# Layer 1 of a gated cross-attention kernel: routing and slot scatters inside the attention's loop, the shared expert as 32 tiles among the experts

## The chip, the cores and the metric

One NeuronCore of a Trainium2 chip runs the whole kernel. The metric is the time of one execution on the device in microseconds. It has five engines with queues of their own, each strictly in order: TensorE (PE; its weight loads are shown as PEld), VectorE (DVE), ScalarE (ACT), GpSimd (POOL) and SyncE (SP, which here only starts transfers). They wait for each other on semaphores.

## What is computed

Four layers, each a gated cross-attention and a gated feed-forward part, on `x` of 16 batches of 256 tokens with 256 features, all in float32. The change touches layer 1:

```
x = x + tanh(g_xattn[1]) * xattn(layernorm(x), ctx)      # 16 heads of 64, 256 keys a batch
h = layernorm(x)                                          # 4096 tokens
top 8 of softmax(h @ router.T) over 64 experts, weights normalised to sum 1
slot of a (token, expert) pair = its count among the expert's tokens so far; only the first 128 count
routed = sum over slots of weight * (silu(xb @ w_gate) * (xb @ w_up)) @ w_down      # 64 x 128 slots
shared = silu(h @ sg) * (h @ su) @ ws_down                # every token, hidden size 192
x = x + tanh(g_ffn[1]) * (routed + shared)
```

## The kernel before

`x` stays in SBUF for the whole kernel, as 32 tiles of 128 tokens (two a batch). The stages run one after the other. Between two stages all engines meet, and POOL clears all semaphores (`zero_semaphores`).

**Attention of layer 1** (`attention_stage`, L53, with the parts that `cross_wide`, L896, hands in). The loop runs over 16 batches, two to a turn of the hardware loop, with the first and the last batch written out. In a batch, 16 slots, one a head. In slot h TensorE does scores of two heads ahead (L376, in even slots), probabilities times values (L411, in odd slots), the transposes of head h's probabilities (L389) and then the slot's job. VectorE does the row maximum of head h+2 (L481), the division of head h+1 (L211, L215), copies out of the value bank (L225) and its share of the job. ScalarE does exponentials (L1055), copies of transposed probabilities (L314) and its share of the job. The jobs are the thirteen projections of the next batch (`plan`, "pro": keys, values, the turned rows `h`, queries) and the two output rows of the batch before ("epi", L1025 and L1034). All jobs share one PSUM bank, `work`: each must be copied out before the next may fill it (`job_before`). `plan` and `epi_slots` say in which slot each stands; slot 14 has none. POOL computes the reciprocal deviations of the norms (`rstds`) and adds a bias to `x`. At the stage's start SP fills the DRAM buffers `x_slots` and `y_sums` with empty rows.

**Routing stage** (`routed_experts`, first block, L1690 to L1930). Once per batch: normalise (L1792 to L1803), turn, router logits (L1898), softmax and top 8 (L1813 to L1826), `hit` and `member` (which token has which expert, L1834, L1839), the count of earlier tokens as matmuls (L1914 to L1919), the slot numbers (L1850 to L1867), and 16 indirect DMAs on POOL that scatter 128 rows each into `x_slots` (L1746). A row holds the 256 features, the 64 weights and the token's number. Beside it the shared expert for the batch (L1906, L1883, L1845, L1926, added to `x` in L541). Two row buffers alternate.

**Experts** (second block, L1931 on). 64 tiles, one an expert. SP loads the expert's weights (576 KB) and its 128 rows of `x_slots` (168 KB) four tiles ahead. TensorE turns the rows (L1986), VectorE copies them (L2072), TensorE makes gate and up (L2000), ScalarE the silu (L2030), VectorE the product (L2083), TensorE the output (L2010), ScalarE scales it (L2043), and POOL adds it to `y_sums` by an indirect DMA (L2057). A last block adds `y_sums` to `x` (L2105 to L2120).

## Time and profile before

| | |
|---|---|
| Median of 3 runs | 5569.3 us (5567.3 to 5570.24) |
| The profiled execution | 5569.27 us, its span 5567.4 us, mean TensorE clock 0.871 |
| TensorE, VectorE, ScalarE, POOL busy | 75%, 54%, 37%, 22% of the span |
| Attention of layer 1, its loop | 844 us |
| Routing stage | 389 us |
| Experts, to the start of the last block | 242 us |
| DMA | mean 55 GB/s over the span; 246 GB/s in the experts |

Busy time of an engine over the whole span says little here, because the stages have different bounds. The reader should look at the stretches of a stage first (busy time of each engine in it, the granted clock of TensorE as a part of full speed, the busy share of the DMA engines), and then at the timeline at its edges. In a timeline a row is one instruction, or some in a row of the same kind: start, length, engine, line, what it writes and reads, how many; in square brackets the time for which the engine sat idle ahead of it and what ended that.

### The profile page before, as it was taken

To read this page: it belongs to the slowest core of one execution; us is meant where nothing else is said; L and a number is where in the kernel's file an instruction comes from. 1 tells how busy PE (TensorE), PEld (TensorE's weight loads), DVE (VectorE), ACT (ScalarE), POOL (GpSimd) and SP (SyncE) were. 2 spreads that over 40 slices of the span, in tenths; PEclk is the share of its full clock that TensorE was granted. 3 is DMA by queue.
4 is the path that set the end of the run, shared out by engine and by line. 5 is a ranking of instruction groups with operands and counts; after the bars stand their busy time and mean duration, and the time that the engine had idled before them with its cause. 6 is when DMAs were issued, how large, how long until landed. Compare 5 with 4: busy or idle time off the path is not lost. (4 is left out here: it accounts for less than half of the span.)

```text
span 5567.4 us, 84574 instructions
## 1 busy us (share of the span) xinstructions
PE 4159.7 (75%) x24604; PEld 2860.6 (51%) x24605; DVE 3005.4 (54%) x8503; ACT 2084.0 (37%) x4708; POOL 1228.4 (22%) x1617
## 2 busy tenths in 40 slices
PE   5776488819928999997555827778969999986606
PEld 3554255506715777775435714555646666653305
DVE  5665677613444555555652257773225565655586
ACT  3776143402204555553111203343124444442371
POOL 3442121140040000001775513231100000000061
PEclk8999688859969999998777958898989999997858
DMA  5442422131225000000105944441000000000001
GB/s 122 92 86 57 110 48 48 33 137 60 64 74 178 7 4 6 4 4 30 51 5 155 253 118 84 82 82 34 0 27 7 4 6 4 6 38 10 0 0 60
DMA packets 216339, 304.60 MB, mean 55 GB/s; under 512 B 37911, under 2 KB 173423, under 8 KB 207922
## 3 DMA queue, kind: packets, MB, share of 16 engines
q1 hardware_dynamic: 178098, 256.49, 17.7%
q0 software_dynamic: 27648, 36.18, 2.7%
q10 hardware_dynamic: 10368, 9.44, 0.5%
q8 instruction: 79, 1.29, 0.1%
q14 instruction: 146, 1.20, 0.1%
HBM read 190.74 MB, written 138.94 MB: 59 GB/s over the span
## 5 line engine op out<-in xcount | busy, mean ns | idle before, releaser
L481 DVE TENSOR_REDUCE L1nmax<-L1score 128x2 f32<-128x512 f32 x256 | 174.8, 683 | 233.7 <-PE L1score L376 233.7
L1746 POOL DMA_INDIRECT x_slots<-L1fh,L1fslot_of x256 | 256.0, 1000 | 79.3 <-issue 79.0
L1047 DVE TENSOR_REDUCE L3nmax<-L3score 128x1 f32<-128x512 f32 x256 | 173.9, 680 | 164.2 <-PE L3score L373 164.2
L314 ACT COPY L3pT<-L3ptp 128x512 f32<-128x512 f32 x256 | 150.2, 587 | 281.8 <-PE L3ptp L389 281.7
L1632 PE MATMUL L3fb<-L3fdownT,x 128*128 128x256 f32 x384 | 87.4, 388 | 217.9 <-DVE x L1600 217.6
L1055 ACT ACTIVATE L1prob<-L1score,L1nmax 128x256 f32<-128x256 f32 x512 | 239.7, 479 | 13.7 <-issue 7.5
L2392 DVE CUSTOM_DVE_ANT_0 L0masked<-L0score,L0maskrows 128x256 f32<-128x256 f32 x512 | 192.0, 419 | 77.8 <-issue 74.9
L2397 DVE TENSOR_REDUCE L2nmax<-L2score 128x2 f32<-128x512 f32 x256 | 171.8, 685 | 95.9 <-PE L2score L2585 94.9
L489 PE MATMUL L1work<-L1stream,L1wkv 128*128 128x256 f32 x512 | 125.2, 388 | 125.4 <-DMA L1stream<-in_ctxT 123.1
L2507 ACT ACTIVATE L0fprobT<-L0ftscore 128x512 f32<-128x512 f32 x256 | 147.5, 602 | 170.9 <-PE L0ftscore L2602 169.3
L2397 DVE TENSOR_REDUCE L0fnmax<-L0fscore 128x2 f32<-128x512 f32 x256 | 172.7, 684 | 59.4 <-PE L0fscore L2585 58.0
L314 ACT COPY L1pT<-L1ptp 128x512 f32<-128x512 f32 x256 | 150.3, 587 | 139.0 <-PE L1ptp L389 130.2
L155 POOL TENSOR_TENSOR L3rstd<-L3mv,eps 128x2 f32<-128x2 f32 x48 | 9.4, 196 | 842.7 <-DVE L3mv L188 842.7
L1632 PEld LDWEIGHTS L3fb<-L3fdownT,x 128*128 128x128 f32 x384 | 72.8, 193 | 233.0 <-DVE x L1600 218.4
L1052 ACT ACTIVATE L3prob<-L3score,L3nmax 128x512 f32<-128x512 f32 x256 | 177.4, 693 | 25.0 <-DVE L3nmax L1047 23.5
L2585 PE MATMUL L2score<-L2ks,L2qs 96*128 96x256 bf16 x512 | 110.2, 302 | 101.9 <-DVE L2nmax L2397 52.3
L155 POOL TENSOR_TENSOR L1rstd<-L1mv,eps 128x2 f32<-128x2 f32 x32 | 6.3, 196 | 790.2 <-DVE L1mv L188 790.2
L784 DVE COPY moe0mT<-moe0tp 128x256 f32<-128x256 f32 x72 | 30.6, 424 | 273.7 <-PE moe0tp L712 273.7
L389 PE MATMUL L3ptp<-ident,L3prob 128*128 128x128 f32 x1024 | 168.4, 287 | 6.8 <-DVE L3prob L215 5.2
L389 PEld LDWEIGHTS L3ptp<-ident,L3prob 128*128 128x128 f32 x1024 | 107.5, 141 | 127.1 <-issue 100.2
L215 DVE TENSOR_SCALAR L1prob<-L1prob,L1rden 128x256 f32<-128x256 f32 x512 | 167.9, 370 | 9.1
L389 PE MATMUL L1ptp<-ident,L1prob 128*128 128x128 f32 x1024 | 167.8, 286 | 5.6 <-DVE L1prob L215 5.6
(517 smaller groups left out, 11327.1 us busy)
## 6 DMA issues: line engine op xcount, KB each, us to landing
L1fwgu<-in_L1fwgu SPq DMA_DIRECT2D x64, 384.0 KB, 3.8
L0ks<-k_parts SPq DMA_DIRECT2D x96, 128.0 KB
L1fwd<-in_L1fwd SPq DMA_DIRECT2D x64, 192.0 KB, 4.1
L2ks<-k_parts SPq DMA_DIRECT2D x96, 128.0 KB
x_slots<-L1empty SPq DMA_DIRECT2D x8, 1344.0 KB, 14.9
L1fxs<-x_slots SPq DMA_DIRECT2D x64, 168.0 KB, 4.2
m_slots<-L0fnothing SPq DMA_DIRECT2D x9, 1024.0 KB, 11.2
moe0rows<-m_slots SPq DMA_DIRECT2D x72, 128.0 KB, 2.0
```

What stands on the lines that cost most here:

```text
L215: ins = nc.vector.tensor_scalar(prob[h % 4][:, t * n:(t + 1) * n], prob[h % 4][:, t * n:(t + 1) * n], rden[:, p, t:t + 1], None, ALU.mult)
L314: nc.scalar.copy(pT[p][:, :, :].rearrange("p a b -> p (a b)"), ptp[:, :]).then_inc(S["pT_copied"], 1)
L389: mm = nc.tensor.transpose(ptp[:, to * P:(to + 1) * P], prob[p][:, k * P:(k + 1) * P], keep["ident"][:, :])
L481: return nc.vector.tensor_reduce(nmax[:, p, :], bank[:, :].rearrange("p (t k) -> p t k", t=QT), AX.X, ALU.max, negate=True)
L1047: return nc.vector.tensor_reduce(nmax[:, p, 0:1], bank[:, :], AX.X, ALU.max, negate=True)
L1052: return nc.scalar.activation(prob[:, :], bank[:, :], ACT.Exp, bias=nmax[:, p, 0:1], accum_out=sums[:, p, 0:1])
L1055: ins = nc.scalar.activation(prob[:, t * SEQ:(t + 1) * SEQ], bank[:, t * SEQ:(t + 1) * SEQ], ACT.Exp, bias=nmax[:, p, t:t + 1], accum_out= ...
L1632: mm = nc.tensor.matmul(yp[q % 2][:, 0:D], oq[q % 2][:, k * P:(k + 1) * P], wT["down"][:, k, :], start=(k == 0), stop=(k == FT - 1))
L1746: nc.gpsimd.indirect_dma_start(dram["x_slots"], bass.IndirectOffsetOnAxis(slot_of[par][:, t, k:k + 1], 0), h[par][:, t, :], None, bounds_c ...
L2392: ins = nc.vector.tensor_tensor_reduce(mask["masked"][h % 2][:, at], score[h % 2][:, at], mask["rows"][:, at], -1.0, FAR, ALU.add, ALU.min ...
L2397: nc.vector.tensor_reduce(nmax[buf][:, :, h], score[h % 2][:, :].rearrange("p (t k) -> p t k", t=QT), AX.X, ALU.max, negate=True).then_inc ...
L2507: nc.scalar.activation(probT[h % (2 * G)][:, :], tscore[h % 2][:, :], ACT.Exp).then_inc(S["exp"], 1)
```

## The change

**Routing.** The block of the routing stage is gone. `cross_wide` of layer 1 gets `expert_routes`: the routing of batch c-1 runs in the attention's body of batch c, in pieces that are tied to slots. VectorE: statistics in slot 5, normalising in slot 6, maximum of the logits in 9, softmax and top 8 in 10 and 11, `hit` in 12, `member` in 13, positions in 14, slot numbers in 15. TensorE: three more jobs on the bank `work`, at 7.75 (four transposes), 8.75 (router) and 13.75 (counting); the quarter means that they stand ahead of the transposes of the next slot. VectorE copies them out at the end of slots 7, 8 and 13. ScalarE: two exponentials after slot 9. POOL: the batch's reciprocal deviation between six and ten scatters; the scatters of batch c-2 run in body c. After the loop the last batch's routing is written out, and the scatters of the last two. Four jobs stand elsewhere: the epilogue in slots 3 and 4 (4 and 6 before), keys 6 in slot 5 (3), values 0 in 6 (5), queries 6 in 14 (15).

**Waits.** In place of `job_before` a job on TensorE waits for the copy of the job ahead of it in the same body (`wait_for_bank`), also in layer 3's attention, whose plan stays.

**Shared expert.** It becomes 32 tiles of 128 tokens in the experts' block: 16 ahead of the experts, two in each of eight groups of ten tiles. A shared tile normalises its rows from `x` with the mean and deviation kept by the routing, runs through the same matmuls with `wsgu` and `wsd`, and is added to `x` on VectorE. SP loads the weights of four experts at once, then waits for all scatters, then loads rows. Its weights and those of the router are loaded ahead of the attention. The row buffers and what is kept for it live through both stages (`layer1`). Ten semaphores are new.

The core of the diff:

```diff
+                route["rstd"](pool, 0)
+                pool.wait_ge(S["zeroed"], 16 * len(fns["fills"]))
+
+                rstds(3, None, None)
+                bias(3)
+                route["scatter"](pool, 0, 0, 0)
+                route["rstd"](pool, 1)
+                route["scatter"](pool, 0, 0, 1)
+                with pool.Fori(1, BATCH // 2 - 1) as i:
+                    for par in (1, 0):
+                        c = 2 * i + 2 - par
+                        rstds(c + 1, None, None)
+                        bias(c + 1)
+                        route["scatter"](pool, c - 2, par, 0)
+                        route["rows_free"](pool, i + 0, 1 - par)
+                        route["rstd"](pool, c - 1)
+                        route["scatter"](pool, c - 2, par, 1)
+                route["scatter"](pool, BATCH - 3, 1, 0)
+                route["rows_free"](pool, BATCH // 2 - 1, 0)
+                route["rstd"](pool, BATCH - 2)
+                route["scatter"](pool, BATCH - 3, 1, 1)
+                route["scatter"](pool, BATCH - 2, 0, 0)
+                route["rows_free"](pool, BATCH // 2 - 1, 1)
+                route["rstd"](pool, BATCH - 1)
+                route["scatter"](pool, BATCH - 2, 0, 1)
...
+
+        def wait_for_bank(pe, kind, j, c, first, last):
+
+            jobs = [job[1:] for job in run_in(first, last)]
+            i = jobs.index((kind, j))
+            if i:
+                wait_for_job(pe, *jobs[i - 1], c)
+            else:
...
                             pv(c, h - 3, par)
                         elif h % 2 == 1 and not first:
                             pv(c - 1, h - 3 + UN, 1 - par)
+                        jobs(h - 0.25)
                         transpose_probs(c, h)
...
+                    kind, j = run_in(False, True)[-1][1:]
+                    wait_for_job(pe, kind, j, BATCH - 1)
                     for j in range(NE):
                         epi_fill(j, BATCH - 1, 1)
+                    for j in range(NR):
+                        if j:
+                            wait_for_job(pe, "route", j - 1, BATCH)
+                        else:
+                            wait_for_job(pe, "epi", NE - 1, BATCH)
+                        route["fill"](pe, j, BATCH - 1, 1).then_inc(S["route_filled"], 1)
...
+    LINKS, R, EARLY = {5: 0, 10: 1, 11: 5, 12: 10, 14: 11, 15: 13}, 16, 6
...
+    def rows_free(pool, half, par):
+
+        pool.wait_ge(S["scattered"][par], 16 * QT * K * half)
+
+    def scatter(pool, b, par, part):
+        if part == 0:
+            wait(pool, S["route_tick"], b)
+            pool.wait_ge(S["slots"], b + 1)
+            nc.gpsimd.tensor_tensor(tick[:, 0:1], keep["eps"][:, 0:1], keep["eps"][:, 0:1], ALU.add
+                                    ).then_inc(S["route_tick"], 1)
+        for i in range(0, EARLY) if part == 0 else range(EARLY, QT * K):
+            t, k = i // K, i % K
+            nc.gpsimd.indirect_dma_start(
+                dram["x_slots"], bass.IndirectOffsetOnAxis(slot_of[par][:, t, k:k + 1], 0), rows[par][:, t, :], None,
+                bounds_check=E * CAP - 1, oob_is_err=False).then_inc(S["scattered"][par], 16)
+
...
+        if slot == 5:
+            dve.wait_ge(S["epi_copied"], QT * (b + 1))
+            take_wait()
+            for t in range(QT):
+                ins = nc.vector.bn_stats(st[:, t, :], x_tile(t))
+            linked(ins)
+            take_wait()
+            for t in range(QT):
+                ins = nc.vector.bn_aggr(mv[:, t, :], st[:, t, :])
+            ins.then_inc(S["route_var"], 1)
+        if slot == 6:
...
+        if slot == 13:
+            for t in range(QT):
+                ins = nc.vector.tensor_reduce(member[:, t, :], hit[:, t, :, :].rearrange("p k e -> p e k"),
+                                              AX.X, ALU.add)
+            ins.then_inc(S["member"], 1)
+        if slot == 14:
+            dve.wait_ge(S["route_copied"], 3 * b + 3)
+            nc.vector.memset(keep["scratch"][:, 2:3], 0.0)
+            dve.wait_ge(S["member"], b + 1)
+            for t in range(QT):
+                ins = nc.vector.tensor_tensor(hit[:, t, :, :], hit[:, t, :, :],
+                                              pos[:, t, :].unsqueeze(1).to_broadcast([P, K, E]), ALU.mult)
+            linked(ins)
...
+    def fill(pe, j, b, par):
+        if j == 0:
+            pe.wait_ge(S["route_normed"], b + 1)
+            return turn(nc, keep, work, rows[par])
...
+    def copy(dve, j, b):
+        dve.wait_ge(S["route_filled"], 3 * b + j + 1)
+        if j == 0:
+            ins = nc.vector.tensor_copy(flat(hT[:, :, :]), work[:, :])
+        else:
+            ins = nc.vector.tensor_copy(flat((logit if j == 1 else pos)[:, :, :]), work[:, 0:QT * E])
+        ins.then_inc(S["route_copied"], 1)
...
+    return dict(slots=[7.75, 8.75, 13.75], exp_slot=9, flags=flags, rstd=rstds, rows_free=rows_free, scatter=scatter,
+                vector=vector, fill=fill, copy=copy, exp=exp)
...
-        plan = [("k", 0, 0), ("k", 2, 1), ("k", 4, 2), ("k", 6, 3), ("v", 0, 5), ("v", 4, 7), ("h", 0, 8), ("v", 8, 9),
-                ("v", 12, 10), ("q", 0, 11), ("q", 2, 12), ("q", 4, 13), ("q", 6, 15)]
-        epi_slots = [4, 6]
+        plan = [("k", 0, 0), ("k", 2, 1), ("k", 4, 2), ("k", 6, 5), ("v", 0, 6), ("v", 4, 7), ("h", 0, 8), ("v", 8, 9),
+                ("v", 12, 10), ("q", 0, 11), ("q", 2, 12), ("q", 4, 13), ("q", 6, 14)]
+        epi_slots = [3, 4]
     kinds, pro_slots = [(kind, m) for kind, m, _ in plan], [s for _, _, s in plan]
...
+    HEAD, GROUP, GROUPS = 16, 10, E // 8
+    PLACES = [0, 1, 3, 4, 5, 6, 8, 9]
+
+    def kind_at(g, p):
+
+        if g is None:
+            return ("S", p, None)
+        if p in PLACES:
+            return ("E", 8 * g + PLACES.index(p), PLACES.index(p))
+        return ("S", HEAD + 2 * g + p // 5, None)
...
+                    for p in PLACES[:AHEAD]:
+                        weights(0, p)
+                    for par in range(2):
+                        sp.wait_ge(S["scattered"][par], 16 * QT * K * BATCH // 2)
+                    for p in PLACES[:AHEAD]:
+                        slots(0, p)
+                    for p in range(PLACES[AHEAD], GROUP):
+                        run(0, p)
+                    with sp.Fori(1, GROUPS - 1) as i:
+                        for p in range(GROUP):
...
+                    def normalise(g, p):
+                        kind, s = kind_at(g, p)[0:2]
+                        if kind == "E":
+                            return
+                        i = shared_par(g, p)
+                        nc.vector.tensor_copy(own_mean[i][:, :], keep["mean"][:, bass.ds(s, 1)])
+                        nc.vector.tensor_copy(own_rstd[i][:, :], keep["rstds"][:, bass.ds(s, 1)]
+                                              ).then_inc(S["shared_link"], 1)
+                        dve.wait_ge(S["shared_link"], s + 1)
+                        nc.vector.tensor_scalar(own[i][:, :], x_tile(s), own_mean[i][:, 0:1], own_rstd[i][:, 0:1],
+                                                ALU.subtract, ALU.mult).then_inc(S["shared_rows"], 1)
...
+                    def add_shared(g, p):
+                        kind, s = kind_at(g, p)[0:2]
+                        if kind == "E":
+                            return
+                        dve.wait_ge(S["y"], count(g, p) + 1)
+                        nc.vector.scalar_tensor_tensor(out=x_tile(s), in0=py[p % 2][:, :], scalar=keep["gate"][:, 3:4],
+                                                       in1=x_tile(s), op0=ALU.mult, op1=ALU.add
+                                                       ).then_inc(S["shared_added"], 1)
+
```

## Rows read from the trace of the kernel before

**Rows 1.** Stretches: us; busy PE, PEld, DVE, ACT, POOL; clock, DMA share, GB/s.

```profile
1722.00:2566.00 844.00, 837.45 (x5017) 603.67 (x5015) 468.40 (x1407) 491.46 (x1509) 45.34 (x75) 1.00 0.04 11
2538.40:2570.80 32.40, 31.43 (x214) 20.86 (x213) 22.92 (x69) 23.23 (x76) 0.00 (x0) 1.00 0.01 2
2589.00:2978.00 389.00, 187.98 (x736) 139.67 (x736) 214.68 (x656) 57.59 (x79) 273.55 (x304) 0.68 0.10 31
2741.60:2763.40 21.80, 11.28 (x46) 8.49 (x46) 13.54 (x42) 3.68 (x5) 17.20 (x19) 0.77 0.06 17
2978.00:3210.00 232.00, 197.73 (x1408) 172.55 (x1408) 62.55 (x256) 51.68 (x128) 111.91 (x128) 0.97 0.95 246
139.00:278.00 139.00, 109.92 (x859) 74.04 (x857) 93.94 (x518) 99.88 (x191) 68.05 (x95) 0.96 0.44 91
```

**Rows 2.** Groups by line, routing stage: busy us, mean ns, idle before.

```profile
L1839 DVE TENSOR_REDUCE L1fmember<-L1fhit 128x64 f32<-128x512 f32 x32 | 31.0, 1009 | 0.6
L541 DVE SCALAR_TENSOR_TENSOR x<-L1fpy,gate,x 128x512 f32 x14 | 10.3, 738 | 0.0
L1845 DVE TENSOR_TENSOR L1fact_h<-L1fsilu,L1fpu 96x512 f32<-96x512 f32 x16 | 10.8, 675 | 0.0
```

**Rows 3.** Timeline (start, us, engine), attention of one batch, slots 8 and 9.

```profile
2240.93 1.14 PE L376 MATMUL L1score<-L1kT,L1qT 64*128 64x256 f32 x8
...
2241.99 0.66 PE L389 MATMUL L1ptp<-ident,L1prob 128*128 128x128 f32 x4
...
2242.10 0.69 DVE L481 TENSOR_REDUCE L1nmax<-L1score 128x2 f32<-128x512 f32 x1 [2.46 <-PE L1score L376]
...
2243.76 0.99 DVE L998 TENSOR_SCALAR L1hT<-L1work,L1gamma,L1beta 128x256 f32<-128x256 f32 x2
...
2244.80 1.59 PEld L498 LDWEIGHTS L1work<-L1wkv,L1stream 128*128 128x128 f32 x8 [0.35 <-DVE L1hT L998]
...
2246.73 1.13 PE L376 MATMUL L1score<-L1kT,L1qT 64*128 64x256 f32 x8
```

**Rows 4.** Timeline, routing stage: weight loads of the counting, first and next.

```profile
2758.07 0.30 PEld L1914 LDWEIGHTS L1fpp<-L1fmember,L1ftri 128*128 128x128 f32 x2 [2.43 <-DVE L1fmember L1839]
...
2759.18 1.60 PEld L1926 LDWEIGHTS L1fpy<-L1fwsd,L1fact_h 96*128 96x128 f32 x8
```

**Rows 5.** The slot scatters: their group, and one scatter of the timeline.

```profile
L1746 POOL DMA_INDIRECT x_slots<-L1fh,L1fslot_of x256 | 256.0, 1000 | 79.3 <-issue 79.0 <-DVE L1fslot_of L1867 0.3
...
2755.43 1.46 POOL L1746 DMA_INDIRECT x_slots<-L1fh,L1fslot_of  x1 [0.30 <-issue]
```

**Rows 6.** Timeline from the attention's end to the first batch's slots.

```profile
2570.52 0.80 DVE L225 COPY L1oT<-L1pvp 128x256 f32<-128x256 f32 x2
...
2581.84 0.48 DVE L1034 SCALAR_TENSOR_TENSOR x<-L1work,gate,x 128x256 f32<-128x256 f32 x1 [3.81 <-PE L1work L1025]
...
2588.62 0.40 SPq L1718 DMA_DIRECT2D L1frouter<-in_L1frouter  x1
...
2593.98 0.75 DVE L1792 BATCH_NORM_STATS2 L1fst<-x 128x6 f32<-128x256 f32 x2 [5.07 <-DMA L1ftokens<-in_tokens]
...
2612.74 0.17 DVE L1867 CAST L1fslot_of<-L1fslotf 128x16 uint32<-128x16 f32 x1
```

**Rows 7.** Timeline from the routing's last scatter to the experts' first load.

```profile
2966.29 0.97 POOL L1746 DMA_INDIRECT x_slots<-L1fh,L1fslot_of  x1 [0.31 <-issue]
2977.57 0.33 SPq L1968 DMA_DIRECT2D L1fwgu<-in_L1fwgu  x1
```

**Rows 8.** Timeline of the experts: second, third and last tile; the next stage.

```profile
2987.63 1.11 PE L2000 MATMUL L1feg<-L1fxT,L1fwgu 128*96 128x128 f32 x8 [0.62 <-DVE L1fxT L2072]
...
2990.46 0.90 PEld L2000 LDWEIGHTS L1feg<-L1fxT,L1fwgu 128*96 128x96 f32 x8 [0.16 <-DVE L1fxT L2072]
...
3199.17 1.11 PE L2000 MATMUL L1feg<-L1fxT,L1fwgu 128*96 128x128 f32 x8 [0.60 <-DVE L1fxT L2072]
...
3220.02 28.97 SPq L2105 DMA_DIRECT2D L1frows<-y_sums  x32
```

More of the change, by code:

```diff
@@ L285, in body @@
                         jobs(h + 0.5)
+                        if route and not first:
+                            route["vector"](dve, h, c - 1, 1 - par)
+                        jobs(h + 0.75)
                         if not last:
@@ L354, in body @@
                         jobs(h + 0.5)
+                        if route and not first and h == route["exp_slot"]:
+                            route["exp"](act, c - 1)
                 def tail():
@@ L1964, in _, with weights @@
                 def _(sp):
-                    def run(e, quarter, b, last):
-                        wait(sp, S["y"], e - AHEAD + 1)
+                    def weights(g, p):
+                        if kind_at(g, p)[0] == "S":
+                            return
+                        e, quarter, b = of_expert(g, p)
+                        e8 = kind_at(g, p)[2]
+                        if e8 >= AHEAD:
+                            sp.wait_ge(S["y"], count(g, PLACES[e8 - AHEAD]) + 1)
+                        elif not (isinstance(g, int) and g == 0):
+                            sp.wait_ge(S["y"], count(g - 1, PLACES[e8 + AHEAD]) + 1)
                         sp.dma_start(wgu[b][:, :, :, :].rearrange("p i k f -> p (i k f)"),
@@ L2020, in _, with run @@
-                    turn_rows(0, 0, 0)
-                    by_experts(pe, run)
-                    outputs(E - 1, AHEAD - 1)
+                    def run(g, p):
+                        hidden(g, p)
+                        if not ends(g, p):
+                            turn_rows(*shifted(g, p, 1))
+                        if not (g is None and p == 0):
+                            outputs(*shifted(g, p, -1))
+                    turn_rows(None, 0)
+                    by_tiles(pe, run)
+                    outputs(GROUPS - 1, GROUP - 1)
@@ new lines, in run @@
+                    def run(g, p):
+                        gate(g, p)
+                        if not ends(g, p):
+                            take(*shifted(g, p, 1))
+                        if not (g is None and p == 0):
+                            add_shared(*shifted(g, p, -1))
+                        if not (isinstance(g, int) and g == GROUPS - 1 and p > GROUP - 4):
+                            normalise(*shifted(g, p, 3))
+                    for p in range(2):
+                        normalise(None, p)
```

594 lines of the change are left out of this document (279 added, 315 removed).

## The prediction

> **What bounds the kernel now.** I read the stretches first (busy time of each engine over chosen windows) [rows 1], then the timelines at the edges of each stage. Three stretches matter. In the attention of layer 1 TensorE is busy 837 of 844 us at the full clock: it is the bound, and VectorE (468), ScalarE (491) and POOL (45) have room. In the routing stage, 389 us long, nothing is busy over three quarters but POOL: 274 us, nearly all of it the 256 slot scatters, 1.00 us each with 0.31 us between two [rows 5]. TensorE has 188 us of work there at clock 0.68. In the experts the DMA engines are busy 95% of the time and TensorE 85%. So the change takes a POOL-bound stage away, puts its VectorE and TensorE work into a TensorE-bound loop, its POOL work into POOL's idle time, and the shared expert into a DMA-bound stage.
>
> **D, the routing stage goes.** From the first load of its weights at 2588.6 to the first load of the experts at 2977.6 it takes 389.0 us [rows 6, 7]. All of it goes; what comes back is below.
>
> **A, loads.** Six more weight loads stand in front of the attention's first matmul. In the routing stage the same six cost 5.4 us from the first issue to the first work [rows 6]. Some of that overlaps with what is loaded already: +3.5 (between 2 and 5.4).
>
> **B, the attention loop.** Fourteen batches (1 to 14) carry a full batch of routing, batch 15 too, with no projections beside it. Batch 0 carries none.
>
> TensorE's own work: job 0, four transposes; job 1, eight weight loads with 64 columns behind each; job 2, ten of them. Ten such took 1.11 us from 2758.07 to 2759.18 [rows 4], so job 2 is 1.1 and job 1 0.9; four transposes are 0.66 [rows 3], of which about 0.2 hides behind the next load, and a job costs some 0.1 to get in. Sum 2.8 us a batch, all on the path, because TensorE has no idle time to put it in. The waits that are new on its queue cost nothing by themselves when they are met early: TensorE has only 6.5 us of idle time in the whole loop [rows 1] with some forty waits a batch (bound: as much again).
>
> VectorE's work: one batch of the routing stage has 13.5 us of it [rows 1], of which 0.74 and 0.68 belong to the shared expert [rows 2]; two copies out of the bank and two small ones come on top, so 13 us. VectorE now has 29 us a batch (468 over 16), then 42 of some 61. Enough on average, but it stands in order, and these places don't fit:
> - Slots 7.75 to 9. Three jobs share the one bank `work` within one and a half slots, where there was one. From the score matmuls at 2240.93 to the next at 2246.73 there are 5.8 us now, with one wait of 0.35 for the copy L998 [rows 3]. Afterwards: scores 1.06, job 0 0.6, transposes 0.4, then job h has to wait for VectorE to copy job 0 out (0.69, as L481 does for as many columns [rows 3]): 0.5 lost. Job 1 has to wait for the copy of job h. That copy takes 0.99 and stands on VectorE behind a row maximum, 0.69, and a division and a copy, 1.0 together (what lies between L481 and L998 [rows 3]): 1.0 lost. The value job behind it waits 0.2 for the logits. Sum 1.7 lost, less the 0.35 of now: +1.4.
> - Slots 12 to 15. A slot with a projection lasts 3.4 (scores 1.06, transposes 0.4, projection 1.93 [rows 3]), and VectorE has 1.5 to 1.8 of its own in it (29 over 16). Slots 12 to 15 get some 7.4 of the 13 us, 1.9 of them in slot 13 (two of 1.01 [rows 2]). Slot 15 has lost its projection to slot 14, and lasts 1.5 us on TensorE against VectorE's 3.6. Followed, job 2 waits 0.35 for `member`, the last query projection 0.15, the transposes of the next batch's head 0 wait 0.7 and head 1 0.3: +1.5. Then VectorE has caught up.
>
> That gives 2.8+1.4+1.5 = 5.7, and I take 6.1, since the loop's jump falls into the second place every other batch: 14 x 6.1 = 85 us. The bounds: 2.8 a batch, if VectorE runs ahead, 15 if every wait falls together. Batch 15 lasts 32.4 us now, with VectorE at 22.9 [rows 1]. With 13 more it has 36, and with its waits for the epilogue and the routing's own chain I take 49: +17. So B = +102 (50 to 220).
>
> POOL in the loop: 16 scatters at 1.31 and about 5 us of other work are 26 of 61 us. The order matters. Six scatters stand ahead of the routing's rstd, from slot 3 on: 8 us, done before the statistics of slot 5, since slots 3 and 4 hold the epilogue, whose matmuls alone last 3.8 us a slot (VectorE's wait for them [rows 6]). Ten stand behind it until slot 10, with the next batch's rstd only at slot 0. I cost POOL's waits at nothing. Without that cover, a scatter twice as long would hold VectorE some 5 us at slot 6: 70 us in all. The row against it: one scatter beside two-input VectorE work took 1.46, not 0.97 [rows 5].
>
> **C, the tail.** After VectorE's last body (2570.5) the next stage began at 2588.6 [rows 6]: 18 us. Now POOL has 32 scatters left then. Batch 14's first six take 8 us; the statistics of batch 15 are ready at +12 (the epilogue of the last batch ends at +11.3 [rows 6]), then ten more until +25. The chain of batch 15 from its statistics to its slots takes as long as the first batch's did, from 2593.98 to 2612.9, 18.9 us [rows 6], so +30. Its 16 scatters (21 us) end at +51; the stage's end takes 6.4 (2582.3 to 2588.6 [rows 6]): +57. So C = 57-18 = +39 (30 to 55). The landing, which the routing stage waited for (11 us from the last scatter to the first load [rows 7], against 6.4), is now hidden behind the first shared tiles.
>
> **E, the experts.** Unhindered, a tile takes 2.83 us (2987.63 to 2990.46 [rows 8]: matmuls, gate, copy, matmuls again). The mean of 63 tiles is 3.40 (2987.63 less one slow start, to 3199.17), which is the DMA engines' pace. A shared tile has the same three steps and VectorE's normalising (about 0.7) and addition (0.5) behind them, 2.0 us of VectorE in 2.83: so 2.83. The first 16 have no DMA in their way: 45.3 us. A group of ten has 8x3.40 = 27.2 us of DMA work and 10x2.83 = 28.3 of the tile chain. Two bounds this near to each other don't both hold exactly: I take 29.3. Floor 28.3, top 32.9, if the two shared tiles come on top of 27.2. The stage: 2.2 to the first matmul (no load to wait for), 1.3 for the slow clock at the start, 45.3, 79 tiles at 2.93 = 231.5, and 20.9 as now from the last tile's first matmul to the next stage (3199.17 to 3220.02). Sum 301, against 242.4 (2977.57 to 3220.02 [rows 7, 8]): E = +59 (50 to 90).
>
> **F, semaphores.** Ten more of them are cleared after every stage. The whole gap between two stages, with 90 cleared, is 6.3 us [rows 6], so at most 0.7 for ten; 14 such gaps: at most 10, I take +5.
>
> **Sum.** 3.5+102+39-389+59+5 = -180.5. The profiled run took 5569.27 us (span 5567.4, 1.9 around it), the same as the median of 5569.3. Forecast **5389 us**.
>
> **Two rules of the Trainium skill.** A scatter that ran beside a VectorE operation with two inputs was stretched from 0.97 to 1.46 us [rows 5]. SBUF — State Buffer (its part on engine and DMA sides) says that VectorE and GpSimd hold a shared port pair in turn, each for a whole instruction, so that the other blocks fully; by that rule, read against VectorE, each of 16 scatters could hold VectorE too. By the trace it is the scatter that waited; VectorE's operations there kept their time, so the sum leaves it at nothing and the second rival has its price. Of the clock the row shows 1.00 with TensorE 99% busy and 0.68 with 48% [rows 1]. TensorE: Matmul & The Clock Gate (Part 4) says that transposes don't count as busy as matmuls do; job 0 is only transposes. By that rule the fourth rival would be likelier than the rows make it.
>
> **The rivals.**
> 1. *VectorE runs ahead enough* and only TensorE's work is added: B is 14x2.8+12 = 51, not 102: 5338. For it: VectorE idles 2.5 us before a row maximum [rows 3]. Against it: three jobs on one bank can't overlap with their copies. Chance 0.2.
> 2. *VectorE is the new bound of the loop*, because scatters hold it (16 x 0.97 = 15.5 us a batch) or because late row maxima and divisions hold up TensorE in most slots: 15 us a batch, B = 228, 5515. For it: VectorE stands still in order at seven new waits a batch. Against it: 42 of 61 us. Chance 0.16.
> 3. *Shared tiles aren't hidden in the DMA's time*: groups at 32.9, +29: 5418. For it: 95% DMA. Against it: four buffers let the loads run on under a shared tile. Chance 0.12.
> 4. *Slower: the clock falls in the attention.* TensorE's 55 us a batch are at the full clock of 2.4 GHz. With waits in every batch it may drop to 1.2 GHz for part of the time. At the routing stage's mean, 0.68, a batch takes 81+3 instead of 61: +23 x 14 = +322, 5711. It decides from a mean of 0.78 down, where the loop has eaten the 180. Against it: the experts, 85% busy, have 0.97, and layer 0's attention, 79% busy, 0.96 [rows 1]; the loop will be at 90%. Chance 0.04.
>
> **How the numbers follow.** The forecast's own case has 0.46, the rivals 0.2, 0.16, 0.12, 0.04; 0.02 for a sum near nothing by several mis-sized terms. The low end is rival 1 with a little less tail, 5325, the high end lies just under rival 2, 5500. A change within 0.2% (11 us) is about what a measurement of this kernel can't tell from none. Faster 0.95, same 0.01, slower 0.04.
>
> **What would show it.** In the changed profile: the attention's loop near 945 us (now 844) and at clock 0.98 or more; TensorE's waits there on job h's copy and on the routing copies near slot 8, and on the divisions at slots 0 and 1; 51 us from VectorE's last body to POOL's last scatter; shared tiles 2.83 us apart in the head, 29 us a group; no wait of VectorE for POOL's rstd. The forecast is wrong if the loop's clock is under 0.9, if a batch grows by over 10 us, or if VectorE waits for POOL at slot 6.

## The result, and the profile after

The changed kernel takes 5397.0 us (median of 4 runs, 5393.7 to 5400.6), the kernel before 5569.8 (4 runs beside it); the ratio is 0.968 (95% interval 0.967 to 0.970), 173 us less. The forecast was 5389, range 5325 to 5500. The profiled executions are 170.1 us apart (spans 5567.4 and 5397.3). The kernel before was timed again beside each group of the runs below and took 5569.2, 5574.1 and 5574.2 us, so medians of different groups can be compared only to within some 5 us; the ratios, each to the kernel before of its own group, don't have this error.

The stretches of the changed kernel, as [rows 1] (start:end, length, busy PE, PEld, DVE, ACT, POOL, granted clock, DMA share, GB/s): the attention's loop, the 16 shared tiles ahead, the ten-tile groups.

```profile
1732.00:2657.00 925.00, 883.86 (x5334) 641.05 (x5332) 640.87 (x2054) 498.71 (x1536) 281.37 (x342) 1.00 0.07 23
2737.00:2785.00 48.00, 45.16 (x332) 41.37 (x333) 26.89 (x93) 6.97 (x16) 0.00 (x0) 0.91 0.22 65
2785.00:3025.00 240.00, 234.40 (x1780) 211.70 (x1779) 87.02 (x356) 57.80 (x143) 108.31 (x124) 1.00 0.88 225
```

TensorE is still the bound of the loop (884 of 925 us) and keeps the full clock of 2.4 GHz; VectorE has gone from 468 to 641 us, POOL from 45 to 281. VectorE waits for POOL's `rstd` of the routing once, 1.2 us, and that is behind the loop; none of the three signs by which the forecast would have been wrong is there (a clock under 0.9, a batch longer by over 10 us, VectorE waiting for POOL at slot 6). Among the experts the DMA engines are 88% busy and TensorE 98%, where it was 95% against 85%.

One batch at slots 8 and 9, as [rows 3] (start, length, engine, line; in brackets idle time and what ended it):

```profile
2233.87 1.13 PE L445 MATMUL L1score<-L1kT,L1qT 64*128 64x256 f32 x8
...
2235.62 0.69 DVE L1127 COPY L1rhT<-L1work 128x512 f32<-128x512 f32 x1 [2.37 <-PE L1work L581]
...
2236.45 0.65 PE L581 MATMUL L1work<-ident,L1h 128*128 128x128 f32 x4 [0.42 <-DVE L1rhT L1127]
...
2237.88 0.99 DVE L1244 TENSOR_SCALAR L1hT<-L1work,L1gamma,L1beta 128x256 f32<-128x256 f32 x2
...
2238.93 1.10 PE L1112 MATMUL L1work<-L1router,L1rhT 128*128 128x64 f32 x8 [0.81 <-DVE L1hT L1244]
...
2242.34 1.13 PE L445 MATMUL L1score<-L1kT,L1qT 64*128 64x256 f32 x8
```

The two waits that the forecast placed here are here: 0.42 us for the copy of job 0 (forecast 0.5) and 0.81 for the copy of job h (1.0). From scores to scores it is 8.5 us, where it was 5.8.

The router's matmuls of three batches in a row:

```profile
1818.05 1.10 PE L1112 MATMUL L1work<-L1router,L1rhT 128*128 128x64 f32 x8 [0.81 <-DVE L1hT L1244]
...
1876.76 1.10 PE L1112 MATMUL L1work<-L1router,L1rhT 128*128 128x64 f32 x8 [0.86 <-DVE L1hT L1244]
...
1938.26 1.10 PE L1112 MATMUL L1work<-L1router,L1rhT 128*128 128x64 f32 x8 [0.86 <-DVE L1hT L1244]
```

58.7 us between the first two, 61.5 between the next two, which have a jump of the hardware loop between them. Before, a batch took 54.5 us, or 54.8 to 55.4 with a jump, and a pair 109.3; now a pair takes 120.2, 121.8 or 122.1. One jump, on both engines:

```profile
2267.93 0.69 DVE L554 TENSOR_REDUCE L1nmax<-L1score 128x2 f32<-128x512 f32 x1 [2.85 <-issue]
...
2269.40 0.66 PE L458 MATMUL L1ptp<-ident,L1prob 128*128 128x128 f32 x4 [2.70 <-DVE L1prob L267]
...
2269.90 2.80 PE L562 MATMUL L1work<-L1stream,L1wkv 128*128 128x256 f32 x8
...
2272.62 1.87 PE L445 MATMUL L1score<-L1kT,L1qT 64*128 64x256 f32 x8
```

VectorE stands still for 2.85 us, and nothing that the profile shows ends that ("issue"). TensorE then waits 2.70 us for the division of head 1, and the projection behind takes 2.80 instead of 1.89 and the scores 1.87 instead of 1.14: the granted clock is 0.63 of full speed from 2269.9 to 2274.5. The pair of batches behind this jump takes 122.1 us. Behind the jump before it the projection took 1.89, and the pair 120.2. The lower clock follows the second and the fourth of the six jumps (projections of 3.14 and 2.80 us), not the other four (1.89 each). It keeps to no pattern: in three runs with the same loop it follows the second and fifth jump (without scatters), the second, fifth and sixth (all shared tiles ahead), the third and fifth (the run further down that undoes two things, f_no_overhead). What decides it stays open. The waits of TensorE over the whole kernel (us in total, times, longest):

```profile
PE L1ptp L458 <- DVE L1prob L267: 24.4, 15, 2.9
...
PE L1work L1112 <- DVE L1hT L1244: 11.7, 14, 0.9
...
PE L1work L581 <- DVE L1rhT L1127: 5.9, 14, 0.4
```

The scatters' group of the page, as [rows 5] (busy us, mean ns, idle ahead); a scatter is as long as before, 0.99 us against 1.00:

```profile
L1016 POOL DMA_INDIRECT x_slots<-L1fh,L1fslot_of x256 | 252.5, 986 | 78.3 <-issue 78.3
```

The tail, as [rows 6], and the experts with the start of the stage behind, as [rows 8]:

```profile
2673.51 0.42 DVE L277 COPY L1oT<-L1pvp 128x256 f32<-128x256 f32 x1
...
2674.48 0.99 POOL L1016 DMA_INDIRECT x_slots<-L1fh,L1fslot_of  x1 [0.55 <-issue]
...
2687.73 0.19 POOL L1000 TENSOR_TENSOR L1rrstd<-L1rmv,eps 128x2 f32<-128x2 f32 x1 [3.58 <-DVE L1rmv L1042]
...
2706.93 0.17 DVE L1103 CAST L1fslot_of<-L1slotf 128x16 uint32<-128x16 f32 x1
...
2727.17 0.97 POOL L1016 DMA_INDIRECT x_slots<-L1fh,L1fslot_of  x1 [0.31 <-issue]
2738.04 0.34 SPq L2015 DMA_DIRECT2D L1fwgu<-in_L1fwgu  x1
...
2784.65 1.04 PE L2079 MATMUL L1feg<-L1fxT,L1fwsgu 128*96 128x128 f32 x8
...
2787.49 1.04 PE L2079 MATMUL L1feg<-L1fxT,L1fwgu 128*96 128x128 f32 x8
...
3022.19 1.04 PE L2079 MATMUL L1feg<-L1fxT,L1fwgu 128*96 128x128 f32 x8
...
3042.33 3.97 SPq L2226 DMA_DIRECT2D L1frows<-y_sums  x8
```

| part | forecast | measured | from |
|---|---|---|---|
| A, loads | +3.5 | +2.2 | stage's first instruction to first matmul, 15.98 and 18.18 us |
| B, attention | +102 | +92.1 | first matmul to VectorE's last body, 886.2 and 978.3 |
| C, tail | +39 | +46.4 | from there to the next stage, 18.1 and 64.5 |
| D, routing stage | -389.0 | -389.0 | |
| E, experts | +59 | +61.8 | 242.5 and 304.3 |
| F, all else | +5 | +16.3 | 8.7 us ahead of layer 1, 7.6 behind it |
| sum | -180.5 | -170.2 | |

D is the same row on both sides and tests nothing. Three things were open: what B consists of and whether POOL has a part in it, what the jump does, and where the 16 us outside layer 1 come from. The score matmuls of layer 1, from the first to the end of the last (842.8 us before, 924.6 after), are the yardstick of the runs below, since tail and other layers don't touch them.

### The profile page after: what moved, and what is told of

The parts are those of the page before. It is cut to its first block and busy times, and to the rows that moved or that the text cites. A ratio compares the mean times of both kernels' runs of the same rounds, so it can differ in the third digit from the quotient of the medians.

```text
span 5397.3 us, 85858 instructions
## 1 busy us (share of the span) xinstructions
PE 4114.4 (76%) x24924; PEld 2849.2 (53%) x24925; DVE 3037.0 (56%) x8759; ACT 2048.4 (38%) x4694; POOL 1224.2 (23%) x1617
## 5 line engine op out<-in xcount | busy, mean ns | idle before, releaser
L1301 ACT ACTIVATE L1prob<-L1score,L1nmax 128x256 f32<-128x256 f32 x512 | 238.7, 476 | 31.8 <-DVE L1nmax L554 18.6
L458 PE MATMUL L1ptp<-ident,L1prob 128*128 128x128 f32 x1024 | 166.7, 286 | 25.2 <-DVE L1prob L267 24.4
L2628 ACT ACTIVATE L0probT<-L0tscore 128x512 f32<-128x512 f32 x256 | 152.5, 596 | 51.9 <-PE L0tscore L2723 51.1
```

Of the source, the lines that this page charges most:

```text
L458: mm = nc.tensor.transpose(ptp[:, to * P:(to + 1) * P], prob[p][:, k * P:(k + 1) * P], keep["ident"][:, :])
L1301: ins = nc.scalar.activation(prob[:, t * SEQ:(t + 1) * SEQ], bank[:, t * SEQ:(t + 1) * SEQ], ACT.Exp, bias=nmax[:, p, t:t + 1], accum_out= ...
L2628: nc.scalar.activation(probT[h % (2 * G)][:, :], tscore[h % 2][:, :], ACT.Exp).then_inc(S["exp"], 1)
```

## Experiments: POOL, VectorE and the jump

**POOL's scatters.** Edit: the 256 scatters go, with the waits for them.

```diff
-        for i in range(0, EARLY) if part == 0 else range(EARLY, QT * K):
-            t, k = i // K, i % K
-            nc.gpsimd.indirect_dma_start(
...
-        pool.wait_ge(S["scattered"][par], 16 * QT * K * half)
+        return
```

> The changed kernel with the 256 slot scatters left out (the slots are computed, but no row reaches its expert, so the routed experts see empty rows and their result is missing; the experts' stage is not compared). The forecast says that POOL's work costs the loop nothing: score matmuls of layer 1 from first to last 924.5 us within 4, the waits of TensorE for the divisions the same 24 us, and only the tail shrinks: batch 15's slots are ready 33 us after VectorE's last body instead of POOL's last scatter 54.5 us after it, so 64 us become about 43. The second rival (scatters hold VectorE): the loop gets shorter by at least one us a batch, 14 us or more.

5356.9 us; yardstick 923.8 us. TensorE's wait for the divisions between 1724 and 2620 us, of the changed kernel:

```profile
PE L1ptp L458 <- DVE L1prob L267: 18.9, 9, 2.9
```

Of this one, with the wait for job h's copy:

```profile
PE L1ptp L458 <- DVE L1prob L267: 18.8, 9, 2.8
PE L1work L1107 <- DVE L1hT L1239: 11.4, 14, 0.8
```

Nothing moves in the loop. That alone wouldn't show that VectorE isn't held, since TensorE is the bound; VectorE's own busy time does: over the 13 batches between the router's first and its fourteenth matmuls it is 546.9 us with the scatters and 543.7 without, 0.2 us a batch. The second rival's first mechanism, a scatter that holds VectorE, falls. The tail shrinks by 27 us (last score matmul to the experts' first transposes, 82.0 to 55.1), against 21 expected: 21 are the last 16 scatters, 2.6 a shorter end behind them, and 3.5 an earlier end of batch 15's chain, 2.3 of these by TensorE's clock in the epilogue.

**VectorE's work of slots 10 to 15** (run e8_light). Edit: `vector` keeps slots 5, 6 and 9; what the others signalled comes from an empty instruction.

```diff
-            linked(nc.vector.tensor_reduce(tot[:, :], e[:, :, :], AX.X, ALU.add))
...
+        if slot == 13:
+            nc.vector.memset(keep["scratch"][:, 2:3], 0.0).then_inc(S["member"], 1)
```

> The changed kernel without VectorE's routing work of slots 10 to 15 (some 10 us a batch: weights, top 8, their indices, membership, places and slots are left out; the scatters get slots beyond the end, so the routed experts' part of the result is missing). The three jobs on TensorE with their copies, the statistics and the normalising stay. Theory (the forecast's split of B: 2.8 us of TensorE's work and 1.4 of waits at slots 8 and 9 a batch, and the rest VectorE's work of slots 12 to 15 with the jump): the score matmuls of layer 1 take 924.5 less 16 for the waits behind the jumps, less some 8 in batch 15, so about 900 us, no less than 895; the 0.42 and 0.81 us waits near slot 8 stay as they are. The rival (VectorE is the bound of the loop, second rival of the forecast): the loop loses a few us in each batch, to 870 us or less.

5351.8 us; yardstick 903.3 us (expected 900). TensorE's waits of this run in the loop:

```profile
PE L1work L1076 <- DVE L1hT L1208: 11.7, 14, 0.9
PE L1work L581 <- DVE L1rhT L1091: 5.9, 14, 0.4
PE L1ptp L458 <- DVE L1prob L267: 4.9, 9, 1.9
```

The waits near slot 8 are untouched, those for the divisions are nearly gone. A batch takes 58.5 us, or 58.9 to 59.2 with a jump, and a pair 117.4: 4.05 a batch more than in the kernel before. The forecast's two terms for this, 2.8 of TensorE's work and 1.4 of bank waits, make 4.2. VectorE stands still at each jump here too, 2.4 to 2.7 us without a releaser, but TensorE waits only 0.3 to 0.6 us behind it. So VectorE's late work costs 21.3 us of the loop. The pairs above say where: six waits of 2.7 us behind jumps and the slow clock behind two of them are 20 of it. The next run puts that to the test.

**The jumps.** Edit, for layer 1 alone:

```diff
-                body(2 * i + 1, i + 0, 1, False, False)
-                body(2 * i + 2, i + 1, 0, False, False)
+                body(1, 0, 1, False, False)
+                body(2, 1, 0, False, False)
+                with eng.Fori(0, 3) as i:
+                    body(4 * i + 3, 2 * i + 1, 1, False, False)
+                    body(4 * i + 4, 2 * i + 2, 0, False, False)
+                    body(4 * i + 5, 2 * i + 2, 1, False, False)
+                    body(4 * i + 6, 2 * i + 3, 0, False, False)
```

> The changed kernel (5397 us) with two jumps left of the six in layer 1's attention loop: batches 1 and 2 stand in line, then three turns of four batches each, the same instructions otherwise. In the changed kernel VectorE stands still for 2.85 us at each jump without a releaser, TensorE waits 2.7 us for the division of head 1 behind it, and the next matmuls run at the lower clock for a while; two batches with a jump take 120.2 to 121.8 us, and one without 58.7. Theory (the jump costs VectorE some 2.9 us, and this had been hidden before, when VectorE had room): four jumps fewer give back 2.8 to 4.4 us each, 14 us, so 5383 us, and the waits for the divisions fall from 24.4 to about 14 us. The rival (VectorE is late at head 1 because of its work of slots 12 to 15, jump or not): no change, 5397 us.

5381.5 us, ratio to the kernel before 0.966 (0.965 to 0.967); yardstick 910.5, 14.1 less, as expected. VectorE's idle time without a releaser ahead of its row maxima, in the tile's view (us, times), in the changed kernel:

```profile
  issue: 17.4, 6
```

In this run:

```profile
  issue: 6.0, 2
```

Six gaps of 2.9 us have become two of 3.0. They belong to the jump, then, and not to the amount of work around it. By the router's matmuls, a batch without a jump takes 58.7 us in both kernels, and the six jumps together cost 20.5 us on top in the changed kernel, the two of this run 6.3: 14.2 less. TensorE's waits for the divisions go from 24.4 us to 9.0, further than the 14 expected: in front of its scores at these two jumps TensorE itself now stands 1.74 and 1.66 us without a releaser, so that it waits less for VectorE behind them. With two batches in a turn it has no such gap of its own. Around the jump shown above, from 2264 to 2269 us, the instruction queue moves three packets (packets, MB, share):

```profile
q14 instruction: 3, 0.02, 1.5%
```

In the 60 us ahead it moves four. The Trainium skill, Runtime: NRT & Kernel Launch (Instruction fetch mechanics), says that an engine's prefetch of instructions runs straight ahead, and that a taken branch out of its window has to fetch its target first. By that rule the place is right, and the runs agree: without the jump the gap is gone. That it is the fetch was not measured by itself.

**Two jobs moved** (run e5_slot15). Edit: the counting behind slot 14's transposes, the last query projection back in slot 15.

```diff
-                ("v", 12, 10), ("q", 0, 11), ("q", 2, 12), ("q", 4, 13), ("q", 6, 14)]
+                ("v", 12, 10), ("q", 0, 11), ("q", 2, 12), ("q", 4, 13), ("q", 6, 15)]
...
-    return dict(slots=[7.75, 8.75, 13.75], exp_slot=9, flags=flags, rstd=rstds, rows_free=rows_free, scatter=scatter,
+    return dict(slots=[7.75, 8.75, 14], exp_slot=9, flags=flags, rstd=rstds, rows_free=rows_free, scatter=scatter,
```

> The changed kernel with two jobs moved: the counting of the routing from in front of slot 14's transposes to behind them, and the last query projection from slot 14 to slot 15. VectorE then doesn't stand 1.44 us at the copy of the counting, and TensorE has 1.9 us of work between the jump's place and head 1's transposes. Theory: the 2.7 us wait behind each of the six jumps goes nearly altogether, with the slow clock that follows it, 18 us, so 5379 us; the waits for the divisions fall from 24 to under 10 us. The rival (VectorE's work is simply too much in slots 12 to 15, so the wait only moves to the transposes of slot 15 or 0): 5397 us, within 5.

5384.0 us, ratio 0.966 (0.964 to 0.967); yardstick 915.4. The wait for the divisions in the loop:

```profile
PE L1ptp L461 <- DVE L1prob L267: 15.4, 10, 2.2
```

Between the two expectations. The wait behind a jump goes from 2.7 to 2.0 us, not to nothing: the cover is worth 0.7 of the 2.85. A batch without a jump takes 58.2 us instead of 58.7. A pair takes 118.6 or 120.4 instead of 120.2 or 121.8, which is 2 x 0.5 and the 0.7. The lower clock follows three of the six jumps here. The step that failed in my expectation is that 1.9 us more on TensorE ahead of head 1 would cover as much of VectorE's gap; why it is only 0.7 wasn't tested.

## Experiments: what was lost outside layer 1

**Ten semaphores**, added to the kernel before by name alone.

```diff
+                 "m0", "m1", "m2", "m3", "m4", "m5", "m6", "m7", "m8", "m9"]
```

> The kernel before with ten more semaphores, used by nothing but cleared after every stage. The changed kernel lost 8.7 us ahead of layer 1 and 7.6 us behind it, which no other term of the sum covers. The forecast's term for the semaphores says +5 (0 to 10), so about 5574 us, and at most 0.7 us in each gap between stages. The rival: all 16 us come with the semaphores, so 5585 us. The other rival: they cost nothing and the 16 us are something else (below 5572).

5587.8 us against 5569.2, ratio 1.0032 (1.0020 to 1.0043): 11 to 24 us. VectorE's waits at two gaps between stages, in the kernel before:

```profile
DVE L1empty L250 <- PEq L46: 9.2, 1, 9.2
...
DVE L2zeros L2456 <- PEq L46: 6.5, 1, 6.5
```

In this run:

```profile
DVE L1empty L250 <- PEq L46: 10.0, 1, 10.0
...
DVE L2zeros L2456 <- PEq L46: 7.4, 1, 7.4
```

0.8 and 0.9 us at these; over the ten gaps of this kind in this view the waits grow by 7.0 us, 0.7 each (0 to 1.6). 14 of them are some 10 us; the rest of the 18.6 stays open. Part of it is what traces differ by: layer 0's attention is the same code in all kernels here, and its projections span 445.9 to 454.5 us in the traces, 445.9 in the kernel before and 450.1 in this run.

**The rule of waits**, in the kernel before:

```diff
-                    elif kind == "pro":
-                        pe.wait_ge(S["pro_copied"], NP * (c + 2) + i + 1)
...
+                            wait_for_bank(pe, kind, j, c, first, last)
```

> The kernel before with the changed kernel's rule of waits on TensorE (every job of an attention loop waits for the copy of the job before it; layers 1 and 3), and nothing else. The forecast costs these waits at nothing: 5569 us, score matmuls of layer 1 from first to last 843 us and of layer 3 841 us, each within 2. The rival: the added wait instructions hold TensorE a little each time, which would explain why layer 3's score matmuls took 846.6 us in the changed kernel instead of 840.8: +6 in layer 3 and as much in layer 1, 5581 us.

5580.7 us, ratio 1.0019 (1.0010 to 1.0027). Score matmuls of layer 3 846.5 us (841.2 before), of layer 1 844.7 (842.8). TensorE's waits in layer 3, in the kernel before:

```profile
PE L3work L508 <- ACT L3v L1010: 12.1, 15, 0.8
...
PE L3work L1025 <- DVE L3cT L998: 2.2, 14, 0.2
```

In this run:

```profile
PE L3work L520 <- ACT L3v L1022: 13.7, 15, 0.9
...
PE L3work L1037 <- DVE L3cT L1010: 4.9, 14, 0.4
```

2.7 and 1.6 us more. So the rule isn't free: about 5 us in layer 3, where plan and work are the same, and 2 in layer 1. In every trace here with the rule in layer 3 its score matmuls span 846.4 to 847.0 us, in every one without it 840.8 to 841.4. The other 4 us of the 11.5 in the medians aren't explained. That a wait instruction costs something when it is met was not separated from waits that last longer.

**The jobs' new places**, on top of that, without routing:

```diff
-        plan = [("k", 0, 0), ("k", 2, 1), ("k", 4, 2), ("k", 6, 3), ("v", 0, 5), ("v", 4, 7), ("h", 0, 8), ("v", 8, 9),
-                ("v", 12, 10), ("q", 0, 11), ("q", 2, 12), ("q", 4, 13), ("q", 6, 15)]
-        epi_slots = [4, 6]
+        plan = [("k", 0, 0), ("k", 2, 1), ("k", 4, 2), ("k", 6, 5), ("v", 0, 6), ("v", 4, 7), ("h", 0, 8), ("v", 8, 9),
+                ("v", 12, 10), ("q", 0, 11), ("q", 2, 12), ("q", 4, 13), ("q", 6, 14)]
+        epi_slots = [3, 4]
```

> As the run with the rule of waits, and the jobs of layer 1's attention moved to the changed kernel's slots too (projections to 5, 6 and 14, epilogue to 3 and 4), without any routing in the loop. The forecast costs the moves by themselves at nothing: 5569 us, score matmuls of layer 1 843 us within 3. The rival: the moves are part of the +5.5 us that a batch grew by; each wait that they bring is paid 14 times, at 1 to 2 us a batch 14 to 28 us, 5583 to 5597 us.

5574.5 us, ratio 1.0006 (0.9997 to 1.0016); yardstick 845.5, 0.8 over the run with the waits alone. The moves cost nothing that shows in the loop. The whole kernel is 6 us faster than the run with the waits alone, though it has the same waits: terms of this size are read from the stages, not from medians of the whole.

**Both undone in the changed kernel** (run f_no_overhead): ten idle semaphores in place of the new ones, and in layer 3 the old rule.

```diff
-        pool.wait_ge(S["route_var"], b + 1)
+        pool.wait_ge(S["peaks"], b + 1)
...
-                            wait_for_bank(pe, kind, j, c, first, last)
+                            if route:
+                                wait_for_bank(pe, kind, j, c, first, last)
```

> The changed kernel with two things undone that are no part of the move itself: its ten new semaphores are replaced by ten that the attention and the experts don't use, so that none more is cleared after a stage, and layer 3's attention has the old rule of waits. Theory: the first cost 0.7 to 0.8 us in each of 14 gaps (in the traces the gap ahead of layer 1 grew from 9.2 to 9.9 us), 10.5 us, and the second 5.3 us (layer 3's score matmuls 841 instead of 847 us), so 5397 - 16 = 5381 us. The rival: the 16 us that the changed kernel lost outside layer 1 are what executions differ by: 5397 us.

5381.5 us, ratio 0.965 (0.964 to 0.967), 15.5 less than the changed kernel and as expected. Layer 3's score matmuls are back at 840.8 us (6.2 less), and the gap ahead of layer 1 at 9.2; nine such gaps are 5.5 us shorter together, 0.6 each, so 14 some 8.5. The two make 14.7 of the 15.5.

## Experiments: the experts, and a version that beats both

**All 32 shared tiles ahead.**

```diff
-    HEAD, GROUP, GROUPS = 16, 10, E // 8
-    PLACES = [0, 1, 3, 4, 5, 6, 8, 9]
+    HEAD, GROUP, GROUPS = 32, 8, E // 8
+    PLACES = list(range(8))
```

> The changed kernel with all 32 shared tiles ahead of the experts, none among them. The forecast's model of the experts' stage: a shared tile costs 2.83 us alone, and in a group of ten (29.5 us against 8 x 3.40 = 27.2 us of loads) only 1.15, because the loads run on under it. So 16 tiles that move out of the groups cost 16 x (2.83 - 1.15) = +27 us: the stage takes 331 instead of 304 us, the kernel 5424. The rival (third rival of the forecast: shared tiles aren't hidden in the DMA's time and cost 2.83 wherever they stand): no change, 5397 us.

5425.6 us (ratio 0.9735, 0.972 to 0.975). Last shared tile, first and last expert, next stage:

```profile
2823.10 1.04 PE L2079 MATMUL L1feg<-L1fxT,L1fwsgu 128*96 128x128 f32 x8
...
2825.93 1.04 PE L2079 MATMUL L1feg<-L1fxT,L1fwgu 128*96 128x128 f32 x8
...
3045.80 1.11 PE L2079 MATMUL L1feg<-L1fxT,L1fwgu 128*96 128x128 f32 x8 [0.56 <-DVE L1fxT L2172]
...
3067.36 12.85 SPq L2226 DMA_DIRECT2D L1frows<-y_sums  x16
```

63 tiles in 219.9 us, 3.49 each, where the group's ten take 29.7 (from the tiles shown further up, 79 in 234.7). A shared tile in a group costs (29.7 - 8 x 3.49) / 2 = 0.9 us (1.15 in the expectation), at the head 2.83. The loads do run on under it; the third rival falls.

**In line** (run g_flat): f_no_overhead with all batches of layer 1's attention written out, and the two jobs moved.

```diff
-            with eng.Fori(0, (BATCH - 2) // 2) as i:
-                body(2 * i + 1, i + 0, 1, False, False)
-                body(2 * i + 2, i + 1, 0, False, False)
+            if route:
+                for c in range(1, BATCH - 1):
+                    body(c, c // 2, c % 2, False, False)
```

> As f_no_overhead, with the batches of layer 1's attention all in line (no jump left), and the counting and the last query projection in the slots of e5_slot15. The four jumps less gave 15.5 us; two more at 3.6 are 7; the move of the two jobs shortened a batch without a jump from 58.7 to 58.2 us, 14 times. So 22 + 6 us less than f_no_overhead: about 5353 us, with two batches in 116.5 us. The rival: what a jump costs is the fetching of the instructions behind it, and in line the fetching itself shows up elsewhere as idle time without a releaser: 5365 us or more.

5356.4 us (5350.6 to 5365.1), ratio to the kernel before 0.961 (0.960 to 0.962), 41 us under the changed kernel: the fastest that computes everything, with the run below within the spread. Yardstick 897.2 us, a batch 58.25 us, no idle time of VectorE ahead of a row maximum without a releaser. Against run e5_slot15, which has the same slots and six jumps, the yardstick is 18.2 us shorter. What is left of TensorE's waits in the loop:

```profile
PE L1work L1133 <- DVE L1hT L1265: 12.4, 14, 0.9
...
PE L1ptp L470 <- DVE L1prob L276: 4.6, 7, 1.9
```

**The logits one slot later**, on top:

```diff
-    return dict(slots=[7.75, 8.75, 14], exp_slot=9, flags=flags, rstd=rstds, rows_free=rows_free, scatter=scatter,
+    return dict(slots=[7.75, 9.75, 14], exp_slot=10, flags=flags, rstd=rstds, rows_free=rows_free, scatter=scatter,
...
-        if slot == 9:
+        if slot == 10:
             dve.wait_ge(S["logits"], 3 * b + 2)
```

(`S["logits"]` is what `S["route_copied"]` is called since f_no_overhead.)

> As g_flat, with the router's logits one slot later (9.75 instead of 8.75), so that they no longer wait for the copy of job h, and VectorE's steps behind them one slot later too (slot 11 then has the work of two). Theory (the 0.81 us wait of TensorE near slot 8 is the shared bank alone): 14 x 0.8 = 11 us less than g_flat, 5342 us. The rival: VectorE's slot 11 has 4.4 us of work in a slot of 3.4, is late at the divisions of slots 12 to 14, and TensorE waits there instead: no gain, 5353 us.

5360.1 us, ratio 0.961 (0.960 to 0.963): no gain. A batch takes 58.5 us. The largest waits in the loop now:

```profile
PE L1work L592 <- DVE L1hT L1264: 5.7, 15, 0.4
PE L1work L1138 <- issue: 5.3, 14, 0.4
```

The 0.89 us in front of the logits are gone, but two waits of 0.38 us a batch stand elsewhere: a job for the copy of `h`, and the counting, for `member` (the "issue" on its line; that it is `member`, and that VectorE's chain now ends later, is argued from the code). TensorE's waits in the loop are 2.3 us less in all than in line (20.1 against 22.4), and yet the yardstick is 3.4 us longer (900.6); that isn't explained. Neither expectation put them there; the rival had the time right and the place wrong.

## Why the prediction was right, point by point

That the forecast was only 8 us off (10 by the profiled runs) is in part luck: B was 10 us too high, C 7, E 3 and F 11 too low. A to E taken one by one lie inside the ranges that it gave.

**A.** +2.2 against +3.5, in a range of 2 to 5.4.

**B.** The structure held. TensorE's work and the bank waits make 4.05 us a batch (4.2 forecast; run e8_light). The third term, +1.5 for slots 12 to 15, rested on VectorE's work against TensorE's by the slot, with waits for `member` (0.35), a projection (0.15) and the heads 0 and 1 (0.7, 0.3). In a batch without a jump next to none of them is there: 58.7 us, where the light run has 58.5. VectorE's cover was enough; what I had as a rounding, "since the loop's jump falls into the second place every other batch", was the whole term: 2.8 to 3.1 us at four of the six jumps and 4.5 at two, against 0.3 to 0.9 before the change. The sizes then nearly met by chance (14 batches 76 us, not 85). Batch 15 cost 16.8 against 17 (from head 1's transposes to VectorE's last body, 27.7 and 44.5 us).

**C.** +46 against +39, inside 30 to 55. Batch 15's slots were ready at +33.6 us and not at +30 (12 + 18.9 is 30.9), its last scatter over at +54.6 and not at +51. Of these 3.6 us, 2.3 are the epilogue's first 16 matmuls at a granted clock of 0.61: 5.97 us, where they took 3.69 in the kernel before. The other half of the error is the end: 6.4 us, taken from VectorE's last instruction to the next stage, is not what stands behind a scatter. From the last scatter's end to the first load it is 9.9 us here, and was 10.3 before [rows 7], when I put the difference down to the landing, to be hidden now. It isn't hidden: the 10 us are there without that wait too. In the run without scatters 7.3 us stand between POOL's last instruction and the first load, so 2.6 of the 9.9 come with the scatter itself, and the rest is the end of the stage.

**E.** The experts took 304.3 us against 301: the head's 2.83 us a tile as forecast, the groups 29.7 against 29.3, as two nearly equal bounds (DMA 88% and TensorE 98% busy) let one expect.

**F.** The mis-sized term, +16.3 against +5. Two steps failed. The bound of 10 for the semaphores was about right (some 8 to 10 by the gaps) and I took half of it with no row behind that; and the new waits were costed at nothing for layer 1, where they cost 2, and not looked at for layer 3, whose loop they touch too and where they cost 5 to 6. Not all of the 16.3 is the change's: 5.3 of the 8.7 us ahead of layer 1 lie inside layer 0's attention, whose code is the same (445.9 and 451.2 us in the two traces).

**The rivals.** The first (VectorE ahead) was true of every batch without a jump, apart from the bank waits. The second, third and fourth are ruled out: no effect of POOL, and VectorE's late work costs 21.3 us in the whole loop, nearly all of it at jumps; groups 29.7 and not 32.9; clock 1.00 over the loop, with job 0's transposes in every batch. On the port rule of the Trainium skill (SBUF — State Buffer) the run without scatters measures what the forecast took from the row: removing 14 x 16 of them changes the yardstick by 0.8 us and VectorE's busy time by 0.2 us a batch.

## What to carry to other kernels

An engine that had much room may have been hiding a cost of its own, here 2.9 us of VectorE at each jump of a loop; before its room is given away, look for idle time without a releaser at the loop's end, and write the loop out if it is there. Count what a change does outside its stage by name (semaphores cleared at every gap, a rule of waits shared by another layer): such small sums missed by 11 us here, while the errors of A to E nearly cancelled. POOL's time in the loop was free here, since nobody waited for its queue, but what it owed at the end was not: 27 us of tail.

## What the runs showed that I had not expected

A jump of this hardware loop stops VectorE for 2.85 to 3.1 us and ScalarE for some 2.3, and in a loop with four batches to a turn TensorE for 1.7. Where TensorE waits behind a jump, its clock falls to the lower level for some 4.5 us at two or three of the six jumps, 1.6 us more each time. Ten semaphores cost 0.6 to 0.7 us a gap in the mean. From the end of the last scatter on POOL to the first instruction of the next stage 10 us pass, with a wait for the landing (10.3) or without (9.9), against 7.3 where no scatter stands ahead.
